# Seven-product (Strassen) form of two binary layers, with the second layer norm and part of layer 0's weights placed ahead of the attention steps

### What is the reference?

```python
xn = layernorm(x)                                      # x: 16384 x 1024
# attention part
key, value, query = xn @ Wk + bk, xn @ Wv + bv, xn @ Wq + bq
kp = tanh(key @ Wkp + bkp) * phase_scale
qp = tanh(query @ Wqp + bqp) * phase_scale
mem_real = cumsum(value * cos(kp))                     # within chunks of 64 tokens
mem_imag = cumsum(value * sin(kp))
ret = (mem_real * cos(qp) + mem_imag * sin(qp)) / sqrt(1024)
attn = xn + (layernorm(ret) * ln_g + ln_b) @ Wo + bo
# binary layers: every weight is +1 or -1, from a boolean
h = s0 * (concat([xn, -xn]) @ sign(k0))                # k0: 2048 x 4096
h = s1 * (2 * relu(h) @ sign(k1))                      # k1: 4096 x 4096
h = s2 * (2 * relu(h) @ sign(k2))                      # k2: 4096 x 1024
out = x + attn + h
```

### What was edited?

Layers 1 and 2 are computed by pairs of output blocks, i and i+16 (layer 1) or i and i+4 (layer 2). The two halves of the input rows, the two output blocks and the two token tiles of a group make a 2x2 block product, which is computed by seven half-size products of 16 matmuls of 128x512 in place of eight (the Winograd form of Strassen's product). Four combined operands of the tokens (T1 to T4, 16 VectorE subtractions of 128x512 each) are made at the start of each layer and group, and combined weights for each pair: P1, P2, P4, P5 and P7 by bit operations on VectorE, P6 and P3 by two fp8 subtractions of 128x2048 on GpSimd. Seven outputs in PSUM are added up for each pair by VectorE and ScalarE. In addition, the statistics and the normalisation of the second eight token blocks and their transposes move from the attention units to the fusing of Wq, the weights of ten more blocks of layer 0 are computed there (12 buffers of their own for blocks 8 to 19), the normalised tokens of group 1 are stored to DRAM and loaded again later, and buffers are laid out anew.

```diff
+MP1 = 0x38383838
+SUM = 0xC0C0C0C0 - (1 << 32)
+H2_SCALE = 1.0 / 1024.0
...
+NK = 20
...
+PRODUCTS = ("P1", "P2", "P3", "P7", "P5", "P6", "P4")
+NPAIR = {"l1": 16, "l2": 4}
+
+PAIRS = [(_l, _g, _i) for _g in range(2) for _l in ("l1", "l2") for _i in range(NPAIR[_l])]
+PAIR_N = {_p: _j for _j, _p in enumerate(PAIRS)}
...
+    for g in range(8, NG):
+        use(("xt", g), 4 + g % 4)
     use(("bias", "q"), 0)
     for u in range(NU):
-        if u in UNIT_XT:
-            use(("xt", UNIT_XT[u]), 4 + u % 2)
...
-    for gr in range(2):
-        if gr:
+    for j, (layer, gr, i) in enumerate(PAIRS):
+        if (layer, gr, i) == ("l1", 1, 0):
             for m in range(32):
-                use(("l0", gr, m), 2 * (n % 4), 2 * (n % 4) + 1)
-                n += 1
-        for m in range(32):
-            use(("l1", gr, m), 2 * (n % 4), 2 * (n % 4) + 1)
-            n += 1
-        for m in range(8):
-            use(("l2", gr, m), 2 * (n % 4), 2 * (n % 4) + 1)
-            n += 1
+                use(("l0", gr, m), 2 * (m % 4), 2 * (m % 4) + 1)
+        for k, prod in enumerate(PRODUCTS):
+            use((layer, gr, i, prod), (7 * j + k) % 8)
...
+    w0k = [sb(f"w0k_{i}", [128, 8, 128], FP8, O_RET + 16384 + 1024 * i) for i in range(NK - NS)]
+
+    def w0_of(n):
+        return w0k[n - NS] if NS <= n < NK else w0_at[n // 32][n % 3]
...
+    hid = {"l1": h1, "l2": h2}
+    O_T = {"l1": (O_RET, O_RET + 16384, O_MISC), "l2": (O_H1, O_H1 + 16384, O_H1 + 32768)}
+    T_sb = {(ly, t): sb(f"{ly}_T{t}", [128, 16, 512], F16, O_T[ly][t - 2]) for ly in O_T for t in (2, 3, 4)}
+    wp8 = {p: sb(f"w_{p}", [128, 16, 128], FP8, O_TMP + 2048 * i)
+           for i, p in enumerate(("P1", "P2", "P3", "P7", "P5", "P6", "P4"))}
+    raw = [sb(f"raw{i}", [128, 32, 128], U8, O_TMP + 14336 + 4096 * i) for i in range(2)]
+    su, s3, c11, sw = [sb(nm, [128, 512], F32, O_TMP + 22528 + 2048 * i)
+                       for i, nm in enumerate(("sum_u", "sum_3", "sum_11", "sum_w"))]
+    accb = [sb(f"accb{i}", [128, GT], F32, O_H1 + 49152 + 4096 * i) for i in range(4)]
+    xr = [sb(f"xr{i}", [128, GT], F32, O_RET + 16384 + 4096 * i) for i in range(2)]
+    xnb = sb("xn_again", [128, 8, GT], F16, O_MISC)
+
+    def operand(layer, prod, kc):
+
+        h = hid[layer]
+        if prod in ("P1", "P5"):
+            return h[:, kc, 0:512] if prod == "P1" else h[:, kc, 512:1024]
+        if prod in ("P2", "P3"):
+            return h[:, 16 + kc, 0:512] if prod == "P2" else h[:, 16 + kc, 512:1024]
+        return T_sb[layer, {"P6": 2, "P7": 3, "P4": 4}[prod]][:, kc, :]
...
+            if w == "q":
+                for g in range(8, NG):
+                    transpose_x(g)
...
-        def layer(name, gr, m, h, below):
-            key = (name, gr, m)
-            n = kr_n[key]
-            e.wait_ge(r_kr, n + 1)
-            ps = take(e, key)
-            w = kr[n % NKR][:].bitcast(FP8)
-            for half in range(2):
-                for kc in range(32):
-                    if m == 0 and half == 0 and (kc == 0 or kc >= 28):
-                        emptied(e, (below, gr, max(kc, 27)))
-                    mm = e.matmul(ps[:, half * 512:half * 512 + 512], lhsT=w[:, kc, :],
-                                  rhs=h[:, kc, half * 512:half * 512 + 512], start=(kc == 0), stop=(kc == 31))
-            mm.then_inc(filled[U[key][1]], 1)
-
-        for gr in range(2):
-            if gr:
+        for j, (layer, gr, i) in enumerate(PAIRS):
+            if (layer, gr, i) == ("l1", 1, 0):
+                e.wait_ge(d_xnb, 16)
                 for m in range(32):
                     layer0(gr, m)
-            for m in range(32):
-                layer("l1", gr, m, h1, "l0")
-            for m in range(8):
-                layer("l2", gr, m, h2, "l1")
+            for prod in PRODUCTS:
+                key = (layer, gr, i, prod)
+                e.wait_ge(r_w8[prod], j + 1)
+                ps = take(e, key)
+                for kc in range(16):
+                    if i == 0 and layer == "l1" and prod == "P1" and kc == 0:
+                        for m in range(28 if gr else 31, 32):
+                            emptied(e, ("l0", gr, m))
+                    if i == 0 and layer == "l2" and prod in ("P1", "P2") and kc >= 14:
+                        e.wait_ge(r_h2, relus(j) - (7 if kc == 14 and prod == "P1" else 3 if prod == "P1" else 0))
+                    if i == 0 and prod in ("P7", "P5", "P6", "P4"):
+                        t = {"P7": 3, "P5": 1, "P6": 2, "P4": 4}[prod]
+                        e.wait_ge(r_T[t], 16 * (2 * gr + (layer == "l2")) + kc + 1)
+                    mm = e.matmul(ps, lhsT=wp8[prod][:, kc, :], rhs=operand(layer, prod, kc),
+                                  start=(kc == 0), stop=(kc == 15))
+                mm.then_inc(filled[U[key][1]], 1)
...
+            if w == "q":
+                ln_rstd(2, 8, 16)
             fuse_evac(w, 1)
+        for g in range(8, NG):
+            xt_evac(g)
...
+        def copy_out(key, out, scale):
+            full(e, key)
+            e.activation(out[:], bank(key), AF.Identity, scale=scale).then_inc(drained[U[key][1]], 1)
+
+        for j, (layer, gr, i) in enumerate(PAIRS):
+            if (layer, gr, i) == ("l1", 1, 0):
                 for m in range(32):
+                    if m == 24:
+                        for k in range(4):
+                            e.wait_ge(d_out[k], 32)
                     relu(e, ("l0", gr, m), h1[:, m, :], tcol("sg0h"))
-            for m in range(32):
-                if gr == 0 and m == 0:
-                    e.wait_ge(d_acc[0], 64)
-                    e.wait_ge(d_acc[1], 64)
-                relu(e, ("l1", gr, m), h2[:, m, :], tcol("sgh"))
-            for m in range(8):
-                n = 8 * gr + m
-                emptied(e, ("l2", gr, m))
-                e.dma_start(out_d[m * 128:m * 128 + 128, gr * GT:gr * GT + GT], accb[n % 4][:]).then_inc(d_out[n % 4], 16)
+            key = (layer, gr, i)
+
+            if j:
+                if PAIRS[j - 1][0] == "l1":
+                    e.wait_ge(r_h2, relus(j - 1))
+                else:
+                    e.wait_ge(r_out, outs(j - 1))
+            else:
+                e.wait_ge(r_acc, 32)
+                e.wait_ge(d_acc[0], 64)
+                e.wait_ge(d_acc[1], 64)
+                e.wait_ge(d_xs, 16)
+            copy_out(key + ("P1",), su, 1.0 if layer == "l1" else tcol("fin"))
+            copy_out(key + ("P3",), s3, 1.0 if layer == "l1" else tcol("fin"))
+            if layer == "l1":
+                emptied(e, key + ("P2",))
+                e.activation(h2[:, i, 0:512], c11[:], AF.Relu, scale=tcol("sgh")).then_inc(r_h2, 1)
+                e.wait_ge(r_c12, j + 1)
+                e.activation(h2[:, i, 512:1024], su[:], AF.Relu, scale=tcol("sgh")).then_inc(r_h2, 1)
+                emptied(e, key + ("P5",))
+                e.activation(h2[:, 16 + i, 512:1024], s3[:], AF.Relu, scale=tcol("sgh")).then_inc(r_h2, 1)
+                emptied(e, key + ("P4",))
+                e.activation(h2[:, 16 + i, 0:512], sw[:], AF.Relu, scale=tcol("sgh")).then_inc(r_h2, 1)
+            else:
+                e.wait_ge(r_out, outs(j))
+                for k in range(2):
+                    m, sl = i + 4 * k, 2 * (i % 2) + k
+                    e.dma_start(out_d[m * 128:m * 128 + 128, gr * GT:gr * GT + GT], accb[sl][:]).then_inc(d_out[sl], 16)
...
+            if NS <= n < NK:
+                e.wait_ge(r_xntm, 8)
...
+            if w == "q":
+                for g in range(8, NG):
+                    ln_stats(g)
             fuse_evac(w, 1)
+            if w == "q":
+                for g in range(8, 10):
+                    ln_norm(g)
+                for g in range(10, NG):
+                    ln_norm(g)
+                    diff0(g - 2)
...
-            if u < 4:
-                ln_stats(8 + 2 * u)
-                ln_stats(9 + 2 * u)
-            if 5 <= u < 13:
-                ln_norm(u + 3)
...
-            if u in UNIT_L0 and UNIT_L0[u] + 3 < 32:
+            if NS + 6 + u < NK + 3:
+                diff0(NS + 6 + u)
...
+        def code_sign(j, prod, bits, code):
+            slot_free(j, prod)
+            e.tensor_scalar(w8[prod], bits, 7, code, op0=ALU.logical_shift_left,
+                            op1=ALU.bitwise_xor).then_inc(r_w8[prod], 1)
+
+        def code_two(j, prod, s_, t_, n, last):
+
+            slot_free(j, prod)
+            e.tensor_tensor(w8[prod], s_, t_, op=ALU.bitwise_xor).then_inc(r_bits, 1)
+            e.wait_ge(r_bits, 4 * j + n + 1)
+            e.scalar_tensor_tensor(w8[prod], t_, 1, w8[prod], op0=ALU.logical_shift_left,
+                                   op1=ALU.bitwise_or).then_inc(r_bits, 1)
+            e.wait_ge(r_bits, 4 * j + n + 2)
+            e.tensor_scalar(w8[prod], w8[prod], 6, last, op0=ALU.logical_shift_left,
+                            op1=ALU.bitwise_xor).then_inc(r_w8[prod], 1)
+
+        def code_a(j):
+
```

(206 more changed lines are left out.)

124 lines of the change are left out of this document (52 added, 72 removed).

### What did one profiled run look like?

The page is one execution under the profiler, slowest core; times in us unless marked ns, Lnnn a source line. Parts: engine busy times, 40 slices in busy tenths (PEclk is TensorE's granted clock), DMA queues, the critical chain, the costliest instruction groups (busy, mean ns, idle before and its releaser), DMA issues.

```text
span 1723.8 us, 19272 instructions; the slowest of 8 cores (1706.6 to 1723.8 us)
## 1 busy us (share of the span) xinstructions
PE 1668.9 (97%) x7824; PEld 756.5 (44%) x7824; DVE 481.0 (28%) x636; ACT 355.6 (21%) x381; POOL 100.5 (6%) x86
## 2 busy tenths in 40 slices
PE   3998999999899999999999999999999999999998
PEld 2443444444344444444444444444444444444443
DVE  5129887899760000000000112330000000000010
ACT  2216675667300000000010001330000000000000
POOL 2001111111000000000011110000000000001010
PEclk9999788899999999999999999999999999999999
DMA  8904114111261111111122332240111111123241
GB/s 199 175 24 118 30 38 69 43 31 32 92 196 39 48 37 37 37 37 37 37 86 86 110 98 56 75 128 25 37 43 44 37 37 37 37 61 110 61 145 38
DMA packets 48662, 116.69 MB, mean 68 GB/s; under 512 B 5312, under 2 KB 21824, under 8 KB 48448
## 3 DMA queue, kind: packets, MB, share of 16 engines
q1 hardware_dynamic: 41376, 92.39, 18.0%
q0 software_dynamic: 4896, 14.69, 5.4%
q10 hardware_dynamic: 2304, 8.39, 1.5%
HBM read 113.36 MB, written 16.78 MB: 75 GB/s over the span
## 4 chain that ended last, share of the span: by engine, by line
PE 88%; DVE 6%; issue 3%; ACT 1%; DMA 1%; DVEq 0%; SPq 0%; ACTq 0%
PE ps L433 64%; PE ps L322 11%; PE ps L383 5%; PE ps L390 2%; PE ps L419 2%; DVE mem L688 2%; PE ps L340 2%; PE ps L348 2%; DVE w L648 1%; DVE wo_sb L708 1%; PE ps L311 0%; DVE n L675 0%; DVE bnd L683 0%; DVE stats_sb L604 0%; DMA xt<-x_tm 0%
## 5 line engine op out<-in xcount | busy, mean ns | idle before, releaser
L433 PE MATMUL ps<-h_sb,kr 128*128 128x512 f16 x5120 | 1105.4, 379 | 2.2 <-DVE po L744 2.2
L433 PEld LDWEIGHTS ps<-h_sb,kr 128*128 128x128 fp8e4 x5120 | 500.9, 98 | 606.5 <-issue 2.6
L448 ACT ACTIVATE h_sb<-ps,tcols_sb 128x1024 f16<-128x1024 f32 x128 | 142.5, 1113 | 1043.9 <-PE ps L433 825.1
L760 DVE TENSOR_SCALAR kr<-kr 128x1024 int32<-128x1024 int32 x80 | 61.3, 768 | 894.7 <-DMA kr<-k1t 692.3
L322 PE MATMUL ps<-xn_sb,w 128*128 128x512 f16 x1024 | 234.5, 390 | 8.8 <-ACT h_sb L448 7.1
L322 PEld LDWEIGHTS ps<-xn_sb,w 128*128 128x128 fp8e4 x1024 | 101.9, 100 | 137.5 <-issue 39.0
L383 PE MATMUL ps<-xn_sb,kq_sb 128*128 128x512 f16 x512 | 128.7, 410 | 1.3 <-issue 1.3
L825 POOL TENSOR_TENSOR accb<-accb,xr 128x1024 f32<-128x1024 f32 x16 | 37.6, 2348 | 1205.0 <-DMA xr<-x_fm 1205.0
L383 PEld LDWEIGHTS ps<-xn_sb,kq_sb 128*128 128x128 bf16 x512 | 52.6, 104 | 68.5 <-issue 38.6
L688 DVE TENSOR_TENSOR_SCAN mem<-mask_sb,bnd 128x1024 f32<-128x1024 bf16 x32 | 74.1, 2316 | 5.4 <-DVE bnd L683 5.2
L390 PE MATMUL ps<-xn_sb,wv 128*128 128x512 f16 x256 | 67.0, 410 | 0.0
(11 more groups left out here) (79 smaller groups left out, 517.2 us busy)
## 6 DMA issues: line engine op xcount, KB each, us to landing
kr<-k1t SPq DMA_DIRECT2D x64, 512.0 KB, 3.8
xt<-x_tm SPq DMA_DIRECT2D x16, 512.0 KB, 9.6
k0r<-k0t SPq DMA_DIRECT2D x64, 128.0 KB, 2.3
k0r<-k0b SPq DMA_DIRECT2D x64, 128.0 KB, 3.2
acc_d<-ob SPq DMA_DIRECT2D x8, 1024.0 KB, 5.1
kr<-k2t SPq DMA_DIRECT2D x16, 512.0 KB, 4.9
accb<-acc_d SPq DMA_DIRECT2D x16, 512.0 KB, 5.9
xr<-x_fm SPq DMA_DIRECT2D x16, 512.0 KB, 7.0
```

Of the source, the lines that this page charges most:

```text
L433: mm = e.matmul(ps[:, half * 512:half * 512 + 512], lhsT=w[:, kc, :], rhs=h[:, kc, half * 512:half * 512 + 512], start=(kc == 0), stop=(kc ...
L448: e.activation(out, bank(key), AF.Relu, scale=scale).then_inc(drained[U[key][1]], 1)
L760: e.tensor_scalar(w, w, 7, PM1, op0=ALU.logical_shift_left, op1=ALU.bitwise_xor).then_inc(r_kr, 1)
```

### How fast was the old version?

| | |
|---|---|
| Time, median of 3 runs | 1718.35 us (1713.88 to 1718.73) |
| Time of the profiled execution | 1725.43 us |
| Span of its slowest core | 1723.8 us (cores: 1706.6 to 1723.8) |
| TensorE matmul (PE) busy | 1668.9 us (97%), 7824 instructions |
| VectorE (DVE) busy | 481.0 us (28%), 636 instructions |
| ScalarE (ACT) busy | 355.6 us (21%), 381 instructions |
| GpSimd (POOL) busy | 100.5 us (6%), 86 instructions |
| Chain that ended last | PE 88%, DVE 6%, issue 3%, ACT 1%, DMA 1% |

### What was predicted before the run?

The prediction took TensorE to bound the kernel where the change acts. Its sum: 1718 - 138 (matmuls) + 15 (GpSimd) + 36 (layer starts) + 3 (last store and sums) - 4 (attention and norm) = 1630 us, range 1590 to 1680.

### Did it help?

Faster: a run takes 2.7% less time than it did.

The changed kernel takes 1668.71 us (median of 4 runs, 1667.78 to 1669.1) against 1716.12 us for the kernel before (median of 4, 1713.15 to 1718.73): a ratio of 0.9725, 95% interval 0.9711 to 0.9739. It is 47.4 us faster; the prediction was 1630 us, a gain of 88 us.

The account below looks back on a forecast made before the run.

Parts of the forecast that it names:

- The matmuls: Layers 1 and 2 on TensorE: 4480 matmuls instead of 5120, so 640 x 0.216 = 138 us leave the path.
- the term for the starts: Four layer starts: VectorE's 64 subtractions (22 us) delay T4 and the second pair's P3; 9 us a start, 36 us in all.
- The allowance for GpSimd: P6 and P3 weights in each pair: subtractions of about 4.7 us nearly fit; 0.4 us lost a pair, 15 us added.
- strongest way to the other side: GpSimd's fp8 subtraction takes 7.5 us, or VectorE delays it equally: 40 pairs wait about 5 us each, about 1780 us; slower 0.06.
- The last store: End of the kernel: the doubled last store and sums add about 3 us.
- The stage ahead of layer 1: Attention and fusing: at most some 10 us come back from relieved VectorE, the crammed norm chain gives 6 back: minus 4.

### Why was the prediction right in direction and range, and half right in size?

**The matmuls.** The prediction took 640 matmuls at 0.216 us, 138 us, off TensorE's path. That is what happened: once under way a pair of output blocks takes 24.17 us, seven products of sixteen matmuls at full clock with no wait.

**The main cause of the measured outcome** is that 138 us of matmuls went and that most of it, 89 us, came back as waits and slow stretches, 77 of them at the four starts of a layer, where the token operands are made: 13 and 7 us at layer 1, 34 and 23 us at layer 2. The other 12 are 2 us of low clock behind the wait ahead of layer 1, 7 us on the two sides of layer 0, and 3 us at the last store. The net of 49 us is the gain, less the few microseconds lost ahead of layer 1. Two runs show it from both sides: with only the order of loads changed, so that the second pair's weight bytes no longer queue behind the accumulators, the kernel took 1650.1 us, 18.7 us less; with 16 of the 64 subtractions of a start left out (the product that needs their result reads another operand) it took 1642.8 us, 25.9 us less.

**The step that failed** is the term for the starts, 9 us for each, 36 us in all; they cost 77. It was built from VectorE's 64 subtractions alone, and for these it was about right: it put P3 of the second pair 7 us late and it was 4.0 to 5.0, it put T4 1 to 3 us late and the pacing of T2 and T4 by VectorE cost up to 3.7. It left out 2 to 3 us of low clock behind each wait. At layer 1 the two starts cost 20 us where 18 were forecast. What it left out above all is the rest of what stands in the same two queues at the start of layer 2. VectorE's program has the addition into an accumulator and the second pair's sign codes ahead of T2, and waited 8 us for the one and 14 us for the other at the first start, 4 and 6 us at the second; the bytes for those codes were behind a residual load that itself waited for a buffer that GpSimd frees. So layer 2's starts cost 57 us in place of 18. The diff shows both orders. In the kernel before the same queue carried both loads, but the weight bytes had six buffers, VectorE had 13 us of idle time for each output block, and TensorE's idle time ahead of its 5120 matmuls was 2.2 us in all.

**The allowance for GpSimd** (15 us, from 4.7 us a subtraction) was not needed. The two subtractions take 3.83 and 3.97 us with 0.27 us between them, 8.1 us where 9.4 were reckoned and 10.4 were to be had. The forecast's strongest way to the other side, subtractions of 7.5 us, was far off. GpSimd and VectorE do hold each other up in most pairs (VectorE's sum of two SBUF tensors has a median of 2.34 us and a least duration of 0.69), but within the slack of both. A pair under way, GpSimd and then VectorE:

```profile
700.91 3.83 POOL L1007 TENSOR_TENSOR w_P<-w_P,w_P 128x2048 fp8e4<-128x2048 fp8e4 x1 [15.95 <-PE ps L472]
705.01 3.98 POOL L1013 TENSOR_TENSOR w_P<-w_P,w_P 128x2048 fp8e4<-128x2048 fp8e4 x1 [0.27 <-POOL w_P L1007]
```

```profile
702.95 2.34 DVE L949 TENSOR_TENSOR sum_u<-sum_u,sum 128x512 f32<-128x512 f32 x1
705.46 0.69 DVE L910 TENSOR_TENSOR sum<-ps,sum_w 128x512 f32<-128x512 f32 x1 [0.17 <-DVE sum_u L949]
706.07 0.68 DVE L910 TENSOR_TENSOR sum_w<-ps,sum_w 128x512 f32<-128x512 f32 x1
706.67 2.60 DVE L832 TENSOR_SCALAR w_P<-raw 128x512 int32<-128x512 int32 x1
711.05 0.69 DVE L910 TENSOR_TENSOR sum<-ps,sum_u 128x512 f32<-128x512 f32 x1 [1.78 <-PE ps L472]
```

The sum of two SBUF tensors ends at 705.3, just behind GpSimd's first subtraction (704.7), the sign code at 709.3, just behind the second (709.0); the sums that read PSUM take 0.69 us in between. Even so VectorE waits for TensorE again at 711. That 15 us were set aside for nothing partly made up for the starts, which cost 41 us more than forecast; without it the forecast would have been 1615 us. So it is in part luck that the error was not larger.

**The last store** was forecast at 3 us more and cost 3 (7.9 us behind the last product, 5 before).

**The stage ahead of layer 1** (second layer norm and ten weight blocks placed ahead of the attention units) was forecast to give 4 us. It gives nothing: with that whole stage put back as it was, the kernel took 1667.2 us against 1668.7, at ratios of 0.9723 and 0.9725, and layer 1 began 3 to 4 us earlier. The forecast read the stage from the profile of one core whose clock was 0.82 between 200 and 350 us, and which began layer 1 at 502.8 us; the six cores without that clock began it at 486 to 490, and with the placement all begin at 492 to 497. No core showed that clock in 13 later executions of the same kernel (0.989 or more on every core), so the forecast rested on a stretch that is not the kernel's usual one. Of the 9 us that TensorE waits for the transposes, 6 were forecast; what comes back from the units is less.

**What the sum would have been** with the measured terms: 138 off, 77 for the starts, 9 for the low clock behind the wait ahead of layer 1 and the two sides of layer 0, 3 for the end and 3 to 6 lost ahead of layer 1 give 43 to 46 us of gain; 47.4 were measured.

### What carries over to other kernels?

When an algorithm with fewer matmuls needs operands made at the start of each stage, look for its price at the starts; here the steady state ran without waits and the four starts took back 77 of 138 us. List, for the first two steps of every stage, all that stands ahead of the needed operand in each engine's order and in each DMA queue, with what each of those waits for. A load that must wait for a buffer holds up every load behind it in its queue; put ahead of it what the critical engine asks for next (18.7 us here). And read the baseline from several cores and executions, since one core's low clock can make an idle stage look full.

### What did the runs show of the hardware?

- VectorE and GpSimd held each other up for whole instructions, in both directions. VectorE's sum of two SBUF tensors takes 0.69 us alone and 2.29 us in the mean here, ending 0.55 us behind GpSimd's instruction where the two overlap; a sign code with one SBUF input takes 0.41 us alone and up to 2.75; sums that read one operand from PSUM keep 0.69 us. The Trainium skill, page "SBUF — State Buffer", section "Who interferes with whom", says that a VectorE instruction with two SBUF inputs contends with a GpSimd instruction that reads SBUF, and that the pair of ports that the two share is an exclusive lock. By that rule, the trace agrees.
- The other way about, one GpSimd addition lasted 9.17 us beside VectorE's subtractions, 2.34 alone. It waited not for one VectorE instruction but through some 18 of 0.34 us each, one right behind the other; in the changed kernel the same happens on cores 0, 2, 4 and 7 at the second start of layer 2 (10.9 to 11.9 us for two additions), and on the other four VectorE's subtractions were held up instead (9.7 us for sixteen in place of 5.4).
- GpSimd's fp8 subtraction took 3.83 us for 2048 elements, its float32 addition 2.35 us for 1024: 1.9 and 2.3 ns an element, the sizes being different.
- A wait of TensorE costs more than its length. In the kernel before, layers 1 and 2 ran at clock 1.00. In the changed kernel the first start of layer 1 has a wait of 5.00 us, and the 16 matmuls behind it took 6.50 us in place of 3.62, most of them at the lower of the clock's two levels (1.2 GHz; the granted clock was 0.54 between 538.6 and 545.1). Behind a wait of 1.44 us, in the kernel without T4's subtractions, they took 3.61 us.

```profile
538.68 6.50 PE L472 MATMUL ps<-h_sb,w_P 128*128 128x512 f16 x16 [5.00 <-POOL w_P L1013]
```

- Cores 0 and 1 of the profiled execution of the kernel before ran at clock 0.82 between 200 and 350 us with TensorE busy throughout; cores 2 to 7 of the same execution had 0.99. The changed kernel shows 0.98 there, and the one with the old stage ahead of layer 1 shows 1.00. It was a matter of that execution, as 13 later ones show a mean of 0.989 or more on every core; why it came is open.
